# A written-out stream for the attention stage: merged value groups, a new tail, and a head that reduces all of quad 0 before its first scores

## The chip, the cores and the metric

One NeuronCore of a Trainium2 chip runs the whole program. Times are device microseconds (us) from start to end of one execution; the profile's span runs from the first to the last instruction. Engines: TensorE (PE) multiplies matrices, VectorE (DVE) and ScalarE (ACT) work element by element, GpSimd (POOL) does small side work, SyncE (SP) issues the transfers of one DMA queue.

## The reference

A block for 1024 tokens of width 512: half a gated feed-forward (width 1376), attention with 32 heads of 16, half a feed-forward again, each on a layer-normalised input.

```python
x = x + 0.5 * ffn(layernorm(x))
h = layernorm(x)
q, k, v = split(clip(h @ w_qkv.T, -8, 8)); q, k = layer_norm(q), layer_norm(k)
scores = where(causal, q @ k.T / 4 + slope[h] * (j - i), -inf)   # per head
x = x + (softmax(scores) @ v) @ w_out.T
x = x + 0.5 * ffn(layernorm(x))
```

## The kernel before

Every product of 32-bit numbers is made in three passes of two-part operands (`three_pass`, high and low parts), except the values. The program is feed-forward, projections of q, k and v, attention, output projection, feed-forward. All waits are semaphores written by hand, and each engine does its instructions in the order in which they are written.

**Attention in quads.** The 32 heads are done four at a time: quads 0 to 7. Per quad there are
- 18 **units** (`max_unit`): a pair of 128x512 score blocks on PE, of which DVE (`reduce_unit`, L1150) takes row maxima. A unit near the diagonal also gets four small mask matmuls;
- the **chain of maxima** (`split_max`, `max_turn`, `copy_max`, `move_max`): DVE joins the maxima, splits them in two parts, PE transposes them (L707), DVE copies them (L1157), SP sends them to memory and back (L488, L492), into two extra rows of the quad's operand `rows`;
- 20 **scores** (`scores`, L732): the same products again, transposed and with the maximum as extra rows, so that ACT can take `exp` at once (L935);
- 12 **values** (`values`, L757): probabilities times v, summed in bank 7, and two **outputs** (`read_outputs`, `out_turn`, `store_outputs`).

Units, scores, the transposes and the outputs share PSUM banks 0 to 6 in a ring, two banks for a unit or a score. `FILLS` works out beforehand which bank each takes and for which earlier reader it waits.

**The order of before.** `ORDER` and `ORDER_0` give 12 places of letters (s score, m unit of the next quad, v value, o output, T transpose of the maxima). One table serves every quad, and the units of quad s+1 lie among the scores of quad s. Each place has at most one value. A value runs one group behind its scores, and `probs` has three buffers.

**The head.** The normalised q and k, in parts, go to memory (`qk_scr`, L478) in four transfers of 2 MB, one for two token tiles. From there 12 transfers load the rows of one quad (`load_rows`, L461, L465): for quad 0 once for the first 512 tokens (after the second `qk_scr` transfer) and once for the others (after the fourth). PE meanwhile projects v: 32 `project_v` steps of three matmuls (4 for each of 8 tiles). The 18 units of quad 0 lie among the last 12 of these steps; the sixth unit is the first that needs the second half of the tokens (`rows_in[0]`).

**The tail.** After the last scores come the output projections (`attn_turn`, `attn_round`, `attn_rest`, `out_project`, `add_attn`), the first of them ahead of the end of quad 7, the other seven after it, with the layer norm for the second feed-forward among them.

Of the kernel before, what the change touches and what calls it, by code (L numbers as in the profile page):

```python
# [59 lines left out]
RING = 3  # L60

FFN_RAW = 3 * D

# [56 lines left out]
LAG = 6  # L120
# [8 lines left out]
def order_of(s):  # L129

    if s < 0:
        return [[("max", 0, k) for k in range(len(FIRST_UNITS))]]
    places, units, outs = [], iter(range(len(UNITS))), iter(range(2))
    for p, letters in enumerate(ORDER if s else ORDER_0):
        g, u = (s, p - LAG) if p >= LAG else (s - 1, p - LAG + NG)
        before = (g, u - 1) if u else (g - 1, NG - 1)
        i, place = 0, []
        for what in letters:
            if what == "s" and 0 <= g < NQ:
                place.append(("score", g, u, i))  # L140
                i += 1
            elif what == "v" and 0 <= before[0] < NQ:
                place.append(("value",) + before)
            elif what == "m" and s < NQ - 1:
                place.append(("max", s + 1, next(units)))
            elif what == "T" and s < NQ:
                place.append(("maxT", s))
            elif what == "o" and s > 0:
                place.append(("out", s - 1, next(outs)))
        places.append(place)  # L150
    return places
# [8 lines left out]
def banks_of(s, score):  # L160
    if s == NQ:
        return (1, 4, 5, 6) if score else (0,)
    return (0, 1, 2, 3) if s < 0 else (0, 1, 2, 3, 4, 5, 6)
# [21 lines left out]
def fills():  # L185
    last = {bank: (0, 0) for bank in range(7)}
    table, at, used, read = {}, {}, 0, 0
    for s in range(-1, NQ + 1):
        for what in (w for place in order_of(s) for w in place if w[0] != "value"):
            score = what[0] == "score"  # L190
            ring = banks_of(s, score)
            first = at.get(ring, 0)
            at[ring] = first + (2 if score or what[0] == "max" else 1)
            taken = sorted(ring[i % len(ring)] for i in range(first, at[ring]))
            free_a, free_b = (max(last[bank][i] for bank in taken) for i in range(2))
            if score:
                table[what] = taken, free_a, free_b, read + 1
                for bank in taken:
                    read += 1
                    last[bank] = 0, read  # L200
            else:
                used += 1
                table[what] = taken, free_a, free_b, used
                for bank in taken:
                    last[bank] = used, 0
    return table


FILLS = fills()
EARLY_FROM = 5  # L210


def macaron_block(nc, x_in, w_ffn, w_qkv, w_out, ln_w, ln_b, ident_in, steps_in, mask_in, floor_in,
                  bias_q, bias_k, out):
    ctx = ExitStack()
    with ctx:
# [35 lines left out]
        maxp = place("maxp", [P, 2, 2, NT * PLACES], F32)  # L252
        qk_stat = place("qk_stat", [P, 2, 2, 6], F32)
# [17 lines left out]
        maxv = place("maxv", [P, 2 * NT * 2], F32, A + 20 * KB + 512)  # L271
        max_parts = place("max_parts", [P, 2, PARTS, 2 * NT * 2], F32R, A + 21 * KB)
# [27 lines left out]
        qk_ps, qkT_ps = [bank[0:2], bank[2:4]], bank[6:8]  # L300
        v_ps = bank[4:6]
        o_ps = bank[7]
        proj_ps, attnT_ps = bank[4:6], bank[2:4]
        lnT_ps[4] = [bank[i] for i in (6, 1, 7, 0)]


# [1026 lines left out]
```

## Time and profile before

| | us |
|---|---|
| median of three runs | 762.83 (762.75 to 763.78) |
| the profiled execution's own time | 765.62 |
| its span | 763.8 |
| PE busy in the span | 729.2 (95%) |
| DVE, ACT busy | 451.0, 345.8 |
| mean granted PE clock | 0.973 |

The difference of 1.8 between own time and span lies outside the first and last instruction. PE is busy nearly throughout, but the profile counts a matmul as busy also while the clock is at half, so busy shares alone do not tell how much work was done.

### The profile page before, as it was taken

To read this page: it belongs to the slowest core of one execution; us is meant where nothing else is said; L and a number is where in the kernel's file an instruction comes from. 1 tells how busy PE (TensorE), PEld (TensorE's weight loads), DVE (VectorE), ACT (ScalarE), POOL (GpSimd) and SP (SyncE) were. 2 spreads that over 40 slices of the span, in tenths; PEclk is the share of its full clock that TensorE was granted. 3 is DMA by queue.
4 is the path that set the end of the run, shared out by engine and by line. 5 is a ranking of instruction groups with operands and counts; after the bars stand their busy time and mean duration, and the time that the engine had idled before them with its cause. 6 is when DMAs were issued, how large, how long until landed. Compare 5 with 4: busy or idle time off the path is not lost.

```text
span 763.8 us, 12118 instructions
## 1 busy us (share of the span) xinstructions
PE 729.2 (95%) x4472; PEld 504.7 (66%) x4472; DVE 451.0 (59%) x627; ACT 345.8 (45%) x637; POOL 40.4 (5%) x73
## 2 busy tenths in 40 slices
PE   4999999999999969899999999998999999999998
PEld 3788887888887845444444444443587888888886
DVE  5734456454678647878788788860277434443343
ACT  3433323443255620266776676777534333333331
POOL 4100001000112120000000000000011000000000
PEclk9999999999999995699999999999999999999999
DMA  8222632223013575415415315001002232232241
GB/s 315 66 101 82 248 123 84 82 85 121 1 56 111 176 253 86 73 24 94 80 20 94 71 27 96 5 3 44 1 2 83 86 120 82 83 117 90 82 137 55
DMA packets 23868, 67.99 MB, mean 89 GB/s; under 512 B 2932, under 2 KB 12148, under 8 KB 23364
## 3 DMA queue, kind: packets, MB, share of 16 engines
q1 hardware_dynamic: 23824, 67.39, 29.9%
q8 instruction: 29, 0.48, 0.3%
q14 instruction: 15, 0.12, 0.1%
HBM read 56.63 MB, written 12.06 MB: 90 GB/s over the span
## 4 chain that ended last, share of the span: by engine, by line
PE 87%; DVE 6%; ACT 3%; DMA 2%; issue 1%; SPq 1%; ACTq 0%; DVEq 0%
PE ring_ps L555 20%; PE ring_ps L557 20%; PE ring_ps L556 20%; PE ring_ps L757 9%; PE ring_ps L732 6%; PE ring_ps L692 6%; DVE maxp L1150 4%; PE ring_ps L741 2%; PE ring_ps L699 2%; ACT probs L935 1%; PE ring_ps L714 1%; PE ring_ps L663 1%; DMA qk_scr<-parts 1%; DMA raw<-w_ffn 1%; PE ring_ps L566 1%
## 5 line engine op out<-in xcount | busy, mean ns | idle before, releaser
L935 ACT ACTIVATE probs<-ring_ps 128x512 f32<-128x512 f32 (+2 forms) x320 | 155.1, 562 | 112.8 <-PE ring_ps L741 97.2
L1150 DVE TENSOR_REDUCE maxp<-ring_ps 128x2 f32<-128x1024 f32 (+5 forms) x163 | 173.0, 1097 | 40.0 <-PE ring_ps L699 19.9
L555 PE MATMUL ring_ps<-xnT_hi,gu_hi 128*128 128x512 f32 x352 | 140.6, 399 | 3.0 <-DVE xnT_lo L987 2.7
L557 PE MATMUL ring_ps<-xnT_hi,gu_lo 128*128 128x512 f32 x352 | 139.9, 398 | 0.0
L556 PE MATMUL ring_ps<-xnT_lo,gu_hi 128*128 128x512 f32 x352 | 139.9, 397 | 0.0
L1028 DVE TENSOR_TENSOR hid<-ring_ps,silu 128x512 f32<-128x512 f32 x44 | 30.4, 691 | 100.5 <-PE ring_ps L557 95.0
L757 PE MATMUL ring_ps<-probs,v_aug 128*32 128x512 f32 (+3 forms) x768 | 83.8, 508 | 3.3 <-ACT oT L915 2.6
L692 PE MATMUL ring_ps<-rows 52*128 52x512 f32 (+3 forms) x384 | 75.8, 435 | 11.3 <-DMA rows<-bias_scr 6.4
L856 ACT ACTIVATE hid_hi<-hid 128x512 fp32r<-128x512 f32 x44 | 27.8, 632 | 129.2 <-DVE hid L1028 129.2
L555 PEld LDWEIGHTS ring_ps<-xnT_hi,gu_hi 128*128 128x128 f32 x352 | 66.8, 190 | 20.2 <-DVE xnT_lo L987 3.1
L557 PEld LDWEIGHTS ring_ps<-xnT_hi,gu_lo 128*128 128x128 f32 x352 | 66.7, 190 | 16.2
L556 PEld LDWEIGHTS ring_ps<-xnT_lo,gu_hi 128*128 128x128 f32 x352 | 66.8, 190 | 15.9
L732 PE MATMUL ring_ps<-rows 54*128 54x512 f32 (+3 forms) x384 | 73.9, 421 | 2.5 <-DVE maxp L1150 1.3
L732 PEld LDWEIGHTS ring_ps<-rows 54*128 54x128 f32 x384 | 34.8, 189 | 55.1 <-DVE maxp L1150 22.7
L555 PE MATMUL ring_ps<-dn_hi,hid_hi 128*128 128x512 f32 x176 | 68.9, 391 | 0.6 <-DVE xnT_lo L987 0.6
L556 PE MATMUL ring_ps<-dn_lo,hid_hi 128*128 128x512 f32 x176 | 68.7, 390 | 0.0
L557 PE MATMUL ring_ps<-dn_hi,hid_lo 128*128 128x512 f32 x176 | 68.7, 390 | 0.0
L995 DVE TENSOR_TENSOR gu_lo<-raw,gu_hi 128x1024 fp32r<-128x1024 f32 x44 | 53.9, 1224 | 13.4 <-ACT gu_hi L831 13.2
L692 PEld LDWEIGHTS ring_ps<-rows 52*128 52x128 f32 x384 | 35.9, 202 | 33.8 <-issue 14.0
L995 DVE TENSOR_TENSOR dn_lo<-raw,dn_hi 128x512 fp32r<-128x512 f32 x44 | 30.4, 691 | 40.5 <-ACT dn_hi L831 40.5
L831 ACT ACTIVATE gu_hi<-raw 128x1024 fp32r<-128x1024 f32 x44 | 46.2, 1049 | 11.8 <-DMA raw<-w_ffn 11.8
L1033 DVE TENSOR_TENSOR hid_lo<-hid,hid_hi 128x512 fp32r<-128x512 f32 x44 | 30.5, 693 | 32.7 <-ACT hid_hi L856 32.7
(83 smaller groups left out, 814.0 us busy)
## 6 DMA issues: line engine op xcount, KB each, us to landing
raw<-w_ffn SPq DMA_DIRECT2D x44, 768.0 KB, 4.3
qk_scr<-parts SPq DMA_DIRECT2D x4, 2048.0 KB, 7.3
rows<-qk_scr SPq DMA_DIRECT2D x28, 256.0 KB
rows<-qk_scr SPq DMA_DIRECT2D x36, 128.0 KB
raw_qkv<-w_qkv SPq DMA_DIRECT2D x1, 3072.0 KB, 11.2
x_tok<-x SPq DMA_DIRECT2D x8, 256.0 KB, 5.2
y<-x_tok SPq DMA_DIRECT2D x8, 256.0 KB, 3.6
xn<-w_out SPq DMA_DIRECT2D x1, 1024.0 KB, 4.8
```

The lines of the kernel that those rows point to most:

```text
L555: pe.matmul(dst, a_hi, b_hi, start=start, stop=False)
L556: pe.matmul(dst, a_hi, b_lo, start=False, stop=False)
L557: return pe.matmul(dst, a_lo, b_hi, start=False, stop=stop)
L692: ins = pe.matmul(ps[a][:, c:c + width], rows[slot][own, 0, j, t * P:(t + 1) * P], rows[slot][own, 1, j, key:key + width], start=c == 0, s ...
L732: ins = pe.matmul(ps[a][:, c * width:(c + 1) * width], rows[slot][own, 1, j, kt * P:(kt + 1) * P], rows[slot][own, 0, j, q0:q0 + width], s ...
L757: ins = pe.matmul(o_ps[VW * h:VW * (h + 1), q0 - b * HALF:HALF], v_aug[:, kt, c:c + VW], probs[:, u % 3, h, 0:(b + 1) * HALF - q0], start= ...
L831: act.activation(dst, src, ACT.Copy).then_inc(w_hi, 1)
L935: act.activation(dst, src, ACT.Exp).then_inc(probs_done, 1)
L995: dve.tensor_tensor(dst, src, hi.bitcast(F32), ALU.subtract).then_inc(w_lo, 1)
L1028: dve.tensor_tensor(hid[:, slot, :], up_ps[slot][:, :], silu[:, slot, :], ALU.mult).then_inc(hid_done, 1)
L1033: dve.tensor_tensor(hid_lo[:, slot, :], hid[:, slot, :], hid_hi[:, slot, :].bitcast(F32), ALU.subtract).then_inc(hid_lo_done, 1)
L1150: ins = dve.reduce_max(dst, src, AX_X)
```

## The change

The places are replaced by one string of letters for all engines (`HEAD`, six times `STEP`, `LAST`), which `stream()` turns into one list `ORDER`. PE, ACT and DVE each walk this list and do their part of each item. With it come these edits:
- **head**: the v steps (V) are items too. Units of quad 0 begin after 16 V instead of 20 and lie one by one among the last 16. The maxima of quad 0 are joined and sent in two pieces (`chain(0)` for tokens 0 to 511, `chain(1)` for the others), so there are nine transposes instead of eight. The fourth `qk_scr` transfer is cut into quad 0's quarter (`quad0_out`) and the rest; the load of quad 0's second half waits for the quarter alone. SP does the first chain's transfers ahead of `load_rows(1)`. Eight units of quad 1, instead of seven, come ahead of the first score;
- **steps**: values stand in pairs (vv) four times per quad; `probs` has five buffers; a wait for a count that an earlier wait on PE already covers is left out;
- **tail**: four output projections (a, p) lie among the scores of quad 7, and four after it;
- the last feed-forward tile works on its 96 true rows instead of 128.

```diff
+HEAD = ("VVVV r VVVV q VVVV r VVVV mVmVmVmVmjV mVmVmTmVmVmVm mVmVmVmVm mVV "
+        "jmmTmmmmmm smsm smsmv smv smv smsmv smsmv ")
+STEP = ("sjmsosvsmmsvTsmsmssmmsmvsmsmvvssmsmvvmsmvvsmsmvvsmmsvo")
+LAST = ("ssvssvjTssosvsssssvvvssvssosvvvvssosasvvsapssapsspssvvvasspvvvo")
-ORDER = ("smsmv", "ssomvT", "ssmv", "smsmv", "smvm", "sv", "smsmv", "smvosm", "smv", "smv", "smsmv", "smmsv")
-ORDER_0 = ("mmTmmmmm", "", "", "", "", "", "smsmv", "smsmv", "smmv", "smv", "smsmv", "smsmv")
...
+def chain(c):
+    if c < 2:
+        return 0, slice(c * HALF, (c + 1) * HALF)
+    return c - 1, slice(0, S)
...
-        probs = place("probs", [P, 3, QH, HALF], F32, B + 48 * KB)
+        probs_of = [place(f"probs{i}", [P, QH, HALF], F32, where + i * 8 * KB)
+                    for i, where in enumerate((B + 48 * KB,) * 3 + (xnT_at - 8 * KB,) * 2)]
...
+                last = j == NT // 2 - 1
+                for n, landed in ((slice(0, 1), quad0_out), (slice(1, DT), parts_out[j % 2])) if last else \
+                        ((slice(0, DT), parts_out[j % 2]),):
+                    sp.dma_start(qk_scr.rearrange("n c p r t -> r n (c p) t")[:, n, :, j * 2 * P:(j + 1) * 2 * P],
+                                 parts[:, j % 2, n].bitcast(F32).rearrange("r n c p t -> r n (c p) t")
+                                 ).then_inc(landed, 16)
...
+            sp.wait_ge(parts_out[0], 16 * NT // 4)
+            sp.wait_ge(quad0_out, 16)
             load_rows(0, slice(HALF, S))
+            move_max(0)
             load_rows(1)
+            sp.wait_ge(parts_out[1], 16 * NT // 4)
             sp.wait_ge(v_clipped, NT)
-            for s in range(NQ):
-                move_max(s)
+            for g in range(NQ):
+                move_max(g + 1)
...
+            def wait_read(n):
+                if n > waited["probs_done"]:
+                    pe.wait_ge(probs_done, n)
+                    waited["probs_done"] = n
...
+                if k == 0 and g == 0:
+                    pe.wait_ge(rows_early, 16 * n_rows_dma)
+                if k == (0 if g else EARLY):
+                    pe.wait_ge(rows_in[g % SLOTS], 16 * n_rows_dma * (g // SLOTS + 1))
...
+                if (g, u, i) == (0, 0, 0):
+                    pe.wait_ge(max_first, 2 * 16)
+                elif (u, i) == (0 if g else HT, 0):
+                    pe.wait_ge(max_in[slot], 2 * 16 * (g // SLOTS + 1))
...
-                pe.wait_ge(probs_done, exps_to(g, u + 1))
+                wait_v()
+                wait_read(exps_to(g, u + 1))
...
-            for t in range(1, NT):
+            attn_turn(EARLY_OUT)
+            for t in range(EARLY_OUT, NT):
                 if t + 1 < NT:
                     attn_turn(t + 1)
+                ln_turn(4, t - EARLY_OUT)
                 out_project(t)
```

How the instructions move, as the built programs have them. First PE in the head, before, from the fifth unit of quad 0 (256 columns) to the seventh; `wv` with `xnT` is a v step:

```order
L692 MATMUL ring_ps<-rows0_94 128x256 [waits ring_a_used]
L692 MATMUL ring_ps<-rows0_94 128x256 x3
L699 MATMUL ring_ps<-mask_57,steps_56 128x2x128 x4
L692 MATMUL ring_ps<-rows0_94 128x512 [waits ring_a_used,rows_in0]
L692 MATMUL ring_ps<-rows0_94 128x512
L555 MATMUL ring_ps<-wv_hi_89,xnT_hi_50 128x512
L556 MATMUL ring_ps<-wv_lo_90,xnT_hi_50 128x512
L557 MATMUL ring_ps<-wv_hi_89,xnT_lo_51 128x512
L692 MATMUL ring_ps<-rows0_94 128x512 [waits ring_a_used,v_clipped]
```

The same place after the change:

```order
L747 MATMUL ring_ps<-rows0_94 128x256 [waits ring_a_used]
L747 MATMUL ring_ps<-rows0_94 128x256 x3
L754 MATMUL ring_ps<-mask_57,steps_56 128x2x128 x4
L587 MATMUL ring_ps<-wv_hi_89,xnT_hi_50 128x512 [waits v_clipped]
L588 MATMUL ring_ps<-wv_lo_90,xnT_hi_50 128x512
L589 MATMUL ring_ps<-wv_hi_89,xnT_lo_51 128x512
L747 MATMUL ring_ps<-rows0_94 128x512 [waits ring_a_used,rows_in0]
L747 MATMUL ring_ps<-rows0_94 128x512
L587 MATMUL ring_ps<-wv_hi_89,xnT_hi_50 128x512
L588 MATMUL ring_ps<-wv_lo_90,xnT_hi_50 128x512
L589 MATMUL ring_ps<-wv_hi_89,xnT_lo_51 128x512
```

The wait for the second half of the rows (`rows_in0`) now has one v step between it and the fifth unit; counted over the whole head it stands behind 21 v steps instead of 23.

SP's queue around the last `qk_scr` transfer and the loads of quads 0 and 1, before (the eleven transfers that follow the first of each load are left out):

```order
L478 DMA qk_scr<-parts_78 128x16x256 [waits part1_done,parts_out1]
L461 DMA rows0_94<-qk_scr 32x2x512 [waits parts_out1,parts_out0]
...
L461 DMA rows1_95<-qk_scr 32x2x1024
...
L488 DMA max_scr<-maxT_83 64x128 [waits ring_a_used,v_clipped]
L492 DMA rows0_94<-max_scr 2x2048 [waits max_out]
```

And after:

```order
L504 DMA qk_scr<-parts_81 128x4x256 [waits part1_done,parts_out1]
L504 DMA qk_scr<-parts_81 128x12x256
L483 DMA rows0_94<-qk_scr 32x2x512 [waits quad0_out,parts_out0]
...
L515 DMA max_scr<-maxT_68 64x128 [waits ring_a_used]
L519 DMA rows0_94<-max_scr 2x2x512 [waits max_out]
...
L483 DMA rows1_95<-qk_scr 32x2x1024
...
L515 DMA max_scr<-maxT_68 64x128 [waits ring_a_used,v_clipped,parts_out1]
```

The load of quad 1's rows has moved behind the first chain's transfers, which wait for a transpose that PE does three units after the `rows_in0` wait.

PE in a step, before, at the end of one quad and the first score of the next (`max_in1`):

```order
L757 MATMUL ring_ps<-probs_98,v_aug_54 32x384 [waits probs_done]
L757 MATMUL ring_ps<-probs_98,v_aug_54 32x384 x3
L692 MATMUL ring_ps<-rows2_96 128x512 [waits probs_done,ring_a_used]
L692 MATMUL ring_ps<-rows2_96 128x512
L732 MATMUL ring_ps<-rows0_94 128x128 [waits probs_done,ring_a_used]
L732 MATMUL ring_ps<-rows0_94 128x128 x3
L741 MATMUL ring_ps<-steps_56,mask_57 128x256 x4
L757 MATMUL ring_ps<-probs_98,v_aug_54 32x256 [waits probs_done]
L757 MATMUL ring_ps<-probs_98,v_aug_54 32x256 x3
L732 MATMUL ring_ps<-rows1_95 128x512 [waits probs_done,ring_a_used,max_in1]
```

And after, from the first score of a quad (`max_in3`) to the first pair of values:

```order
L784 MATMUL ring_ps<-rows3_97 128x512 [waits ring_a_used,max_in3]
L784 MATMUL ring_ps<-rows3_97 128x512
L793 MATMUL ring_ps<-steps_56,mask_57 128x128 x4
L747 MATMUL ring_ps<-rows0_94 128x512 [waits probs_done]
L747 MATMUL ring_ps<-rows0_94 128x512
L754 MATMUL ring_ps<-mask_57,steps_56 128x128 x4
L784 MATMUL ring_ps<-rows3_97 128x512 [waits probs_done,ring_a_used]
L784 MATMUL ring_ps<-rows3_97 128x512
L747 MATMUL ring_ps<-rows0_94 128x512 [waits probs_done]
L808 MATMUL ring_ps<-probs2_100,v_aug_54 32x512 x4
L808 MATMUL ring_ps<-probs3_101,v_aug_54 32x384 x4
```

The values of the old quad now come in pairs behind the first scores of the new one, and without a wait of their own.

## Rows read from the trace of the kernel before

**Rows 1.** Windows by stage: busy us (instructions) per engine, PE clock, DMA share, GB/s.
```profile
286.43:303.20 16.77, 16.77 (x50) 8.51 (x50) 11.52 (x11) 0.00 (x0) 0.00 (x0) 0.50 0.60 98
309.40:327.10 17.70, 15.80 (x97) 8.05 (x99) 13.57 (x16) 3.92 (x8) 0.00 (x0) 0.52 0.60 97
335.80:509.10 173.30, 169.37 (x1738) 79.91 (x1734) 143.37 (x174) 120.98 (x252) 0.00 (x0) 1.00 0.30 54
509.10:548.20 39.10, 34.60 (x324) 13.75 (x321) 4.63 (x13) 31.03 (x66) 0.00 (x0) 0.96 0.07 23
548.20:574.80 26.60, 26.60 (x140) 22.26 (x139) 18.23 (x32) 8.59 (x14) 3.74 (x8) 1.00 0.00 1
```

**Rows 2.** Timeline, PE, head: start us, us, engine line op [idle before <-releaser].
```profile
274.15 0.55 PE L692 MATMUL ring_ps<-rows 52*128 52x128 f32 x4
...
275.76 0.55 PE L692 MATMUL ring_ps<-rows 52*128 52x128 f32 x4
...
279.68 0.39 PE L699 MATMUL ring_ps<-mask,steps 64*128 64x256 bf16 x4
...
286.43 0.80 PE L692 MATMUL ring_ps<-rows 52*128 52x512 f32 x2 [6.35 <-DMA rows<-bias_scr]
...
288.73 0.79 PE L692 MATMUL ring_ps<-rows 52*128 52x512 f32 x2
...
309.41 0.55 PE L692 MATMUL ring_ps<-rows 52*128 52x128 f32 x4 [1.60 <-DVE v_aug L1120]
```

**Rows 3.** Timeline, SP's DMA issues, head.
```profile
277.78 0.79 SPq L461 DMA_DIRECT2D rows<-qk_scr  x2
...
284.72 0.90 SPq L461 DMA_DIRECT2D rows<-qk_scr  x2
...
313.01 0.52 SPq L488 DMA_DIRECT2D max_scr<-maxT  x1
...
314.86 0.53 SPq L492 DMA_DIRECT2D rows<-max_scr  x2
```

**Rows 4.** The chain that ended last, the fourth `qk_scr` transfer: start us, us, what.
```profile
270.57 7.14 DMA qk_scr<-parts
```

**Rows 5.** Windows in the head, for the DMA share and GB/s (columns as in rows 1).
```profile
272.00:277.00 5.00, 5.00 (x36) 3.23 (x35) 2.32 (x3) 0.27 (x1) 0.00 (x0) 1.00 1.09 387
...
298.00:300.00 2.00, 2.00 (x6) 0.91 (x5) 2.00 (x4) 0.00 (x0) 0.00 (x0) 0.50 0.00 0
```

**Rows 6.** Timeline, PE, one quad of the steady stage.
```profile
392.72 0.61 PE L757 MATMUL ring_ps<-probs,v_aug 128*32 128x512 f32 x4
393.26 0.50 PE L732 MATMUL ring_ps<-rows 54*128 54x512 f32 x2
...
394.55 0.45 PE L692 MATMUL ring_ps<-rows 52*128 52x512 f32 x2
394.93 1.07 PE L757 MATMUL ring_ps<-probs,v_aug 128*32 128x512 f32 x8
395.93 0.73 PE L732 MATMUL ring_ps<-rows 54*128 54x512 f32 x4
...
398.89 0.33 PE L707 MATMUL ring_ps<-ident,max_parts 128*128 128x128 f32 x1
...
406.49 0.50 PE L692 MATMUL ring_ps<-rows 52*128 52x512 f32 x2
406.82 0.34 PE L732 MATMUL ring_ps<-rows 54*128 54x128 f32 x4
...
407.90 0.50 PE L732 MATMUL ring_ps<-rows 54*128 54x512 f32 x2
```

**Rows 7.** Timeline, all engines, the end of quad 7.
```profile
546.54 0.43 PE L757 MATMUL ring_ps<-probs,v_aug 128*32 128x128 f32 x8
546.73 1.29 DVE L1196 TENSOR_TENSOR aT_lo<-ring_ps,aT_hi 128x512 fp32r<-128x512 f32 x2 [8.49 <-ACT aT_hi L920]
...
548.84 0.42 DVE L1208 TENSOR_TENSOR attn<-ring_ps,rsum 128x256 f32<-128x256 f32 x1
```

More of the change, by code:

```diff
@@ L59 @@
 SLOTS = 4
-RING = 3
+N_PROBS = 5
+EARLY_OUT = 4
 FFN_RAW = 3 * D
+F_LAST = F - (FT - 1) * P
 RAW_FFN = (0, 2 * FT)
@@ L187, in fills @@
     table, at, used, read = {}, {}, 0, 0
[L188 to L205, printed above, removed]
+    order = stream()
@@ new lines, in fills @@
+    v_end, last_from = order.index(("project_v", NT - 1, DT - 1)), len(order) - sum(c != " " for c in LAST)
+    for place, what in enumerate(order):
+        score = what[0] == "score"
+        if what[0] not in ("score", "max", "maxT", "out"):
+            continue
+        ring = RING_FIRST if place < v_end else RING if place < last_from else RING_LAST[score]
+        first = at.get(ring, 0)
+        at[ring] = first + (2 if score or what[0] == "max" else 1)
+        taken = sorted(ring[i % len(ring)] for i in range(first, at[ring]))
+        free_a, free_b = (max(last[bank][i] for bank in taken) for i in range(2))
+        if score:
+            table[what] = taken, free_a, free_b, read + 1
+            for bank in taken:
+                read += 1
+                last[bank] = 0, read
+        else:
+            used += 1
+            table[what] = taken, free_a, free_b, used
+            for bank in taken:
+                last[bank] = used, 0
@@ L807, in _ @@
-            for s in range(-1, NQ + 1):
-                step(s)
-            for t in range(1, NT):
+            for what, *of in ORDER:
+                if what == "project_v":
+                    project_v(*of)
+                elif what == "qk_turn":
+                    qk_turn(*of)
+                elif what == "score":
+                    scores(*of)
+                elif what == "value":
+                    values(*of)
+                elif what == "max":
+                    max_unit(*of)
+                elif what == "maxT":
+                    max_turn(*of)
+                elif what == "out":
+                    out_turn(*of)
+                elif what == "attn":
+                    attn_turn(*of)
+                elif what == "project":
+                    out_project(*of)
@@ L845, in round_down, with step @@
                     hi_of(dn_hi[:, slot, :], raw[:, rs, 2 * D:])
-                def step(k, parity, more=True):
+                def step(k, parity, more=True, rows=P):
                     slot = (k0 + parity) % 2
@@ L881, in ffn @@
                                            ACT.Copy).then_inc(wqkv_hi_done, 1)
-                step(FT - 1, 0, more=b == 0)
+                step(FT - 1, 0, more=b == 0, rows=F_LAST)
             ffn(0, 0)
@@ L1065, in ffn @@
                                               ALU.subtract).then_inc(wqkv_lo_done, 1)
-                step(FT - 1, 0, more=b == 0)
+                step(FT - 1, 0, more=b == 0, rows=F_LAST)
             def add_y(n, b):
```

348 lines of the change are left out of this document (162 added, 186 removed).

## The prediction

> **What bounds the kernel now.** I read the windows by stage first. From 335.8 to 509.1 six quads run alike in 173.3 us, 28.9 each; PE is busy 169.37 of it at full clock, DVE 143.37, ACT 120.98 [rows 1]. So PE's own order and its short waits set the pace, with DVE not far behind: 143.37 / 6 = 23.9 per quad. From 548.2 to 574.8 PE streams without a gap [rows 1]. The two places that leave PE idle or slow are the head and the end of quad 7, and there the timelines tell why.
>
> In the head PE has done the fifth unit by 280.1 and then waits 6.35 us for the second half of quad 0's rows [rows 2]. The fourth `qk_scr` transfer is issued at 270.57 and lands 7.14 later, at 277.7 [rows 4]; only then, at 277.78, does SP begin its twelve row loads, which take it until 284.72 [rows 3]; the last lands just ahead of 286.43. When PE starts again, its clock is at half, 1.2 GHz of 2.4, and stays there for the 16.77 us to 303.2 [rows 1], though its matmuls are back: a v step with a unit takes 288.73 - 286.43 = 2.30 instead of 275.76 - 274.15 = 1.61 [rows 2]. After a wait of 1.60 ahead of the first unit of quad 1 [rows 2], the clock is at half once more in nearly all of the next 17.7 us [rows 1].
>
> **Head, step by step.** *Arrival.* Two v steps fewer stand ahead of the sixth unit. A v step costs 1.61 less what a unit takes; I take 0.7 to 0.9. PE comes to the wait near 278.4 instead of 280.1.
>
> *Release.* Quad 0's quarter is a fourth of the 2 MB. The engines move 387 GB/s then [rows 5], so the other three quarters are 1.57 MB / 387 GB/s = 4.1 us, and the quarter lands near 277.7 - 4.1 = 273.6 (bounds: 272.4, a quarter of the 7.14 after the issue, and 277.7, no gain). From SP's first row load to the release it was 286.43 - 277.78 = 8.65; most is SP's issuing, and the rows' data, which lie in the same queue behind the three quarters until 277.7, have time to catch up while SP still issues. Release: 273.7 + 8.65 = 282.4, 4.0 earlier.
>
> *The clock.* The wait shrinks from 6.35 to 282.4 - 278.4 = 4.0. Since 1.60 was enough in one place, I take it that the clock falls here too and is half for as long as before, 16.8 us.
>
> *To the first unit of quad 1.* Before: 309.41 - 286.43 = 22.98. Two v steps more now lie in it (1.2 each, between the full and the half price of pitch less unit) and the first chain's transpose (0.35); the wait of 1.60 for v goes, as quad 1 starts in banks 0 to 3, which v doesn't use. 22.98 + 2.4 + 0.35 - 1.6 = 24.1, so 306.5.
>
> *Quad 1's rows.* This is what SP's moved order can cost. `load_rows(1)` stood right behind quad 0's load, began at 284.72 [rows 3], and the queue was empty by 298.0 [rows 5]: 13.3. Now it follows the first chain: the transpose comes two pitches and a unit after the release, 282.4 + 2 x 2.30 + 0.8 = 287.8; the copy waits for a reduction and ends near 289.5; out to memory 314.86 - 313.01 = 1.85, the two issues back 0.53 [rows 3]: 291.9. Plus 13.3: 305.2, 1.3 ahead of 306.5. Hidden, but only just.
>
> Head: 309.41 - 306.5 = 2.9 gained. From there to 335.8 both versions do the rest of quad 1's 18 units under DVE (13.57 busy of 17.7, [rows 1]); first scores now don't wait for the maxima, but PE is then held by the reductions anyway, so I count nothing. Bounds: a clock that stays up gives a transpose at 282.4 + 2 x 1.61 + 0.7 = 286.3, rows of quad 1 at 303.7, gain 5.7. A clock at half until 309: the 4.6 us that ran at full speed cost 2 more, the two v steps 1.9 each: loss 1.
>
> **Steps.** A value of 512 columns takes 395.93 - 394.93 = 1.00 to the next score, and its second half 393.26 - 392.72 = 0.54 of it, so a half that is followed by another value's half takes 0.46: a pair saves 0.08 at the seam. Ahead of a value a unit takes 394.93 - 394.55 = 0.38, ahead of a score 406.82 - 406.49 = 0.33 [rows 6]: 0.05, and I allow up to 0.17 behind units with masks. So 0.13 to 0.25 for each of four pairs; with 0.23, being nearer to the masked units which most of the pairs follow, 0.92 per quad and 5.5 over six. The waits that are left out I count at nothing: they sit in PE's queue while the matmul ahead still streams. Bounds: zero, if the longer runs of units and scores between values make PE wait for DVE as much as the pairs save; and, were PE's small waits to go too, a fifth of the distance to DVE's 23.9 (1.0 per quad) on top, 11.5.
>
> **Tail.** From 509.1 to 574.8 there are 65.7 us, in which PE is busy 34.60 + 26.60 = 61.2 and idle 4.5 [rows 1]; the clock 0.96 over 39.1 costs about 1.6, so the work is 59.6. Ten seams in `LAST` save 10 x 0.23 = 2.3: 57.3. Idle that must come: after the last value the outputs' chain is bare, as the early projections are used up. It took 549.26 - 546.54 = 2.7 to the stored output; transposes, ACT's copy and DVE's remainder follow, each near 1.29 / 2 = 0.65 [rows 7]; 4.7 in all, of which PE fills about 2.2 with transposes: 2.5 idle. Before the first early projection ACT has more to do than PE; I give that 3.4 (of the 4.5 before). 57.3 + 5.9 = 63.2, gain 2.5. Bounds: 5.9 idle less 3.4 gives 5.9 gained; 4.5 + 4.7 idle gives a loss of 0.8.
>
> The 96 rows of the last tile change no streamed column: nothing.
>
> **Sum.** 2.9 + 5.5 + 2.5 = 10.9 off the profiled execution's 765.62: 754.7. That execution lies 2.8 above the median of the three, 762.83, and the change is to be compared with the median: **752.0**. A measurement of this kernel can tell about 0.2%, 1.5 us, from no change.
>
> **Rivals.** *The clock is not lost, or comes back soon after the release.* For it: the wait is a third shorter. Against: 1.60 us cost the clock before, and 16.77 us of v steps and units did not bring it back [rows 1, 2]. Head 5.7, and steps that also lose some waits, say 8: with 2.5, 16 gained, 747. The Trainium skill, "TensorE: Matmul & The Clock Gate", section "Part 1: The HAM clock gate", says that "the default state is throttled, and activity releases the throttle". By that rule taken simply the half-clock stretch after the release would be short and the time would be this rival's; the trace's 16.77 us at half with PE counted busy speak against it.
>
> *The chain of maxima is no longer covered (slower).* Before, the transpose at 398.89 has until 407.90 [rows 6], 9.0, ahead of the next quad's first score. In `STEP` there are five scores, five units and one value between: at 0.33 for a plain one and some 0.5 for one with masks, and 1.00 for the value, about 5.4, and up to 1 more where DVE holds the units. The chain needs 0.3 for the transpose, a copy behind up to one reduction (0.3 to 1.5), 1.85 out, 0.53 issue and, an estimate from the way out, 1.85 back: 4.8 to 6.0. If it comes 1.0 late in each quad, six quads lose 6, more than the pairs save; all gains together, 10.9 / 6, are gone at 1.8 late. For it: 9.0 shrinks to about 6. Against: at the middle of both it just fits.
>
> *The steps gain little.* Pairs leave DVE without a finished unit for some 2 us, then five units come in one run, which DVE, at up to 23.9 / 18 = 1.3 a unit, does in 6.6 and PE with the scores in about 4.5; what the seams save comes back as waits. Head 2.9, steps 0, tail 1: 759.
>
> *Quad 1's rows come later than 306.5* because the queue is busy with the quarters: every us late is a us lost, at most about 3: 755.
>
> **Chances.** My forecast, 748 to 756: 0.50. The better clock, 740 to 748: 0.20. Small gains, 756 to 761.3 (steps or quad 1's rows): 0.17. Within 1.5 of 762.83: 0.05. Slower, mainly the uncovered chain: 0.08. Faster in all 0.87. A range of 743 to 760 leaves out about 0.08 below and 0.12 above; the forecast's own range is 748 to 756.
>
> **What would show it.** In the head: the wait for `rows_in0` ends near 282.4 with the clock at half soon after; the first unit of quad 1 stands near 306.5, and the wait ahead of it names a unit's bank or nothing, not a transfer. In the steps: 28.0 per quad, values two by two with 0.46 per half, and no wait of the first score on `max_scr`. In the tail: projections among the scores, PE idle about 2.5 after the last value, 63 us from the last quad's middle to the feed-forward. I would be wrong by much if the clock stood up in the head, or if the first score of each quad waited for its maxima.

## The result, and the profile after

| | median us | runs | to the kernel before |
|---|---|---|---|
| before | 763.37 (761.83 to 764.82) | 10 | |
| changed | 758.43 (756.35 to 761.1) | 10 | 0.9932, 95% 0.9916 to 0.9948 |

The change gains 4.9 us; I had forecast 10.9. The profiled execution took 756.98 with a span of 755.2, mean PE clock 0.975. 758.43 lies in the range of "Small gains", to which I had given 0.17, but for neither of the two reasons named there. Taken stage by stage, the sum I had made is not just too large: it names the wrong places.

Windows of the changed kernel, by stage (columns as in rows 1); the first row is a stretch of the first feed-forward:

```profile
50.00:100.00 50.00, 50.00 (x222) 41.04 (x221) 20.83 (x25) 16.88 (x24) 0.00 (x0) 1.00 0.43 159
...
279.19:303.38 24.19, 22.92 (x86) 11.76 (x87) 17.73 (x23) 0.00 (x0) 0.00 (x0) 0.67 0.43 75
303.38:312.25 8.87, 6.80 (x41) 3.82 (x42) 8.24 (x12) 0.00 (x0) 0.00 (x0) 0.62 0.23 52
312.25:330.64 18.39, 17.53 (x137) 7.99 (x138) 14.07 (x15) 11.46 (x22) 0.00 (x0) 0.72 0.44 74
330.64:504.00 173.36, 165.13 (x1739) 81.39 (x1736) 140.84 (x172) 121.49 (x252) 0.00 (x0) 1.00 0.31 54
504.00:550.60 46.60, 44.06 (x368) 23.67 (x370) 12.07 (x27) 31.26 (x66) 2.40 (x6) 1.00 0.07 20
550.60:569.43 18.83, 15.87 (x96) 12.97 (x89) 11.48 (x20) 7.95 (x13) 0.79 (x2) 1.00 0.00 1
```

The same stretch of the feed-forward in the kernel before, and its tail as one window:

```profile
50.00:100.00 50.00, 50.00 (x218) 40.58 (x217) 19.82 (x24) 16.88 (x24) 0.00 (x0) 1.00 0.41 157
509.10:574.77 65.67, 61.17 (x462) 35.97 (x459) 22.86 (x45) 39.59 (x80) 3.74 (x8) 0.97 0.04 14
```

The six steps take 173.36 where they took 173.30 [rows 1]; the tail, 504.0 to 569.43, takes 65.43 where it took 65.67. But in 50 us of a feed-forward, with PE busy throughout and the clock full in both, PE now does 222 matmuls instead of 218. No instruction of that stage was changed in number or order (the last tile's rows excepted).

The two profiled executions differ by more than the medians: 765.62 - 756.98 = 8.64. Of these, 5.3 lie ahead of the fourth `qk_scr` transfer and 3.3 in the second feed-forward. Part of the 5.3 is chance: the first gate matmuls followed each other every 0.43 us until 19.7 us in the kernel before, and every 0.23 us from their start at 13.6 in the changed one; in x2, below, with the operands in the old place and a quick start, the fourth transfer is issued at 268.51 instead of 270.57. So the 4.9 of the medians is the figure to go by.

The head of the changed kernel: the chain that ended last at quad 0's quarter, then SP's first and last row-load groups, PE's first rows after its waits, and ScalarE's table load for the exp (start us, us, engine line op [idle before <-releaser]); they answer to [rows 2 to 4]:

```profile
265.23 3.46 DMA qk_scr<-parts
```
```profile
268.76 1.57 SPq L483 DMA_DIRECT2D rows<-qk_scr  x2
...
276.62 0.75 SPq L487 DMA_DIRECT2D rows<-bias_scr  x1
```
```profile
279.19 0.80 PE L747 MATMUL ring_ps<-rows 52*128 52x512 f32 x2 [6.32 <-DMA rows<-bias_scr]
...
303.38 0.56 PE L747 MATMUL ring_ps<-rows 52*128 52x128 f32 x4 [0.35 <-DVE maxp L1199]
305.71 0.45 PE L762 MATMUL ring_ps<-ident,max_parts 128*128 128x128 f32 x1 [1.30 <-DVE max_parts L1228]
```
```profile
313.62 1.28 ACT L990 ACT_TABLE_LOAD   x1 [47.98 <-PE ring_ps L793]
```

Since the whole kernel has moved, I count from the issue of the fourth `qk_scr` transfer: 270.57 before [rows 4], 265.23 now. The release of the sixth unit came 286.43 - 270.57 = 15.86 after it, now 279.19 - 265.23 = 13.96: 1.9 earlier. PE came 279.19 - 6.32 - 265.23 = 7.64 after it, before 286.43 - 6.35 - 270.57 = 9.51: also 1.9 earlier, so the wait is as long as it was. The first unit of quad 1 comes 38.15 after it instead of 38.84; the steps begin 65.41 after it instead of 65.2. Nothing is left of the head's gain.

### The profile page after: what moved, and what is told of

It is laid out like the page before. It is cut to its first block, busy times and chain, and to the rows that moved or that the text cites. A ratio compares the mean times of both kernels' runs of the same rounds, so it can differ in the third digit from the quotient of the medians.

```text
span 755.2 us, 11954 instructions
## 1 busy us (share of the span) xinstructions
PE 714.8 (95%) x4473; PEld 501.9 (66%) x4473; DVE 450.8 (60%) x637; ACT 345.9 (46%) x637; POOL 39.7 (5%) x73
## 4 chain that ended last, share of the span: by engine, by line
PE 85%; DVE 6%; ACT 4%; SPq 2%; DMA 2%; issue 1%; DVEq 0%; ACTq 0%
PE ring_ps L587 19%; PE ring_ps L588 19%; PE ring_ps L589 19%; PE ring_ps L808 9%; PE ring_ps L784 6%; PE ring_ps L747 6%; DVE maxp L1199 4%; ACT probs L990 2%; PE ring_ps L754 1%; PE ring_ps L793 1%; PE ring_ps L769 1%; DMA raw<-w_ffn 1%; PE ring_ps L690 1%; PE ring_ps L598 1%; SPq L483 1%
## 5 line engine op out<-in xcount | busy, mean ns | idle before, releaser
L587 PE MATMUL ring_ps<-xnT_hi,gu_hi 128*128 128x512 f32 (+1 forms) x352 | 137.6, 391 | 3.1 <-DVE xnT_lo L1036 1.9
L589 PE MATMUL ring_ps<-xnT_hi,gu_lo 128*128 128x512 f32 (+1 forms) x352 | 137.2, 390 | 0.0
L588 PE MATMUL ring_ps<-xnT_lo,gu_hi 128*128 128x512 f32 (+1 forms) x352 | 137.1, 390 | 0.0
L587 PEld LDWEIGHTS ring_ps<-xnT_hi,gu_hi 128*128 128x128 f32 (+1 forms) x352 | 65.2, 185 | 19.6 <-issue 2.9
L589 PEld LDWEIGHTS ring_ps<-xnT_hi,gu_lo 128*128 128x128 f32 (+1 forms) x352 | 65.2, 185 | 14.8
L588 PEld LDWEIGHTS ring_ps<-xnT_lo,gu_hi 128*128 128x128 f32 (+1 forms) x352 | 65.3, 185 | 14.5
L587 PE MATMUL ring_ps<-dn_hi,hid_hi 128*128 128x512 f32 (+1 forms) x176 | 68.8, 391 | 0.5 <-DVE xnT_lo L1036 0.4
L588 PE MATMUL ring_ps<-dn_lo,hid_hi 128*128 128x512 f32 (+1 forms) x176 | 68.6, 390 | 0.0
L589 PE MATMUL ring_ps<-dn_hi,hid_lo 128*128 128x512 f32 (+1 forms) x176 | 68.6, 390 | 0.0
L1082 DVE TENSOR_TENSOR hid_lo<-hid,hid_hi 128x512 fp32r<-128x512 f32 (+1 forms) x44 | 30.5, 693 | 32.7 <-ACT hid_hi L901 32.7
```

Of the source, the lines that this page charges most:

```text
L587: pe.matmul(dst, a_hi, b_hi, start=start, stop=False)
L588: pe.matmul(dst, a_hi, b_lo, start=False, stop=False)
L589: return pe.matmul(dst, a_lo, b_hi, start=False, stop=stop)
L1082: dve.tensor_tensor(hid_lo[0:rows, slot, :], hid[0:rows, slot, :], hid_hi[0:rows, slot, :].bitcast(F32), ALU.subtract).then_inc(hid_lo_don ...
```

## Experiments

All ratios are to the kernel before, run beside each kernel. "Other result" marks kernels that do not compute what the reference does.

| run | edit | median us | ratio, 95% |
|---|---|---|---|
| x1_before_moved | before, three small tiles moved | 756.89 | 0.9910 (0.9877 to 0.9942) |
| x2_after_back | changed, the three tiles back | 763.09 | 0.9990 (0.9967 to 1.0012) |
| x6_pad128 | before, 128 B of padding | 757.79 | 0.9938 (0.9905 to 0.9971) |
| x7_pad1024 | before, 1024 B of padding | 765.58 | 1.0022 (0.9997 to 1.0048) |
| x3_old_steps | changed, old order of steps | 759.30 | 0.9938 (0.9911 to 0.9965) |
| x4_half_max | changed, reductions halved (other result) | 749.85 | 0.9834 (0.9793 to 0.9875) |
| x11_cheap_new | changed, both readers cheap (other result) | 736.40 | one run |
| x12_cheap_old | x3, both readers cheap (other result) | 744.92 | one run |
| x9_spread | x5, units spread out | 773.03 | 1.0096 (1.0063 to 1.0129) |
| x8_undivided | changed, fourth transfer whole | 760.71 | one run |
| x5_v_in_wait | changed, v steps in the wait, two smaller edits | 749.68 | 0.9821 (0.9793 to 0.9848) |
| x10_parts_off | x5, `parts` off the 512 | 748.76 | 0.9789 (0.9761 to 0.9818) |

### Where the 4.9 us come from: the place of the operands

The diff holds one thing that I had passed over: the small tiles `maxv`, `max_parts` and `maxT` no longer lie inside region A, but ahead of it. Regions A and B, with the weights of both feed-forwards and of the projections, so begin 1152 bytes later in each partition: at 91648 = 179 x 512 instead of 90496 = 176 x 512 + 384.

**x1_before_moved**: the kernel before with only this.
```diff
         maxp = place("maxp", [P, 2, 2, NT * PLACES], F32)
+        maxv = place("maxv", [P, 2 * NT * 2], F32)
+        max_parts = place("max_parts", [P, 2, PARTS, 2 * NT * 2], F32R)
+        maxT = place("maxT", [PARTS * 2 * NT * 2, P], F32)
...
-        maxv = place("maxv", [P, 2 * NT * 2], F32, A + 20 * KB + 512)
-        max_parts = place("max_parts", [P, 2, PARTS, 2 * NT * 2], F32R, A + 21 * KB)
-        maxT = place("maxT", [PARTS * 2 * NT * 2, P], F32, A + 22 * KB)
```


> The kernel before with one edit: the three small tiles of the maxima (1152 bytes per partition) are placed ahead of the two big operand regions, as in the changed kernel, which moves every feed-forward, projection and output operand by 1152 bytes. Theory A (the gain comes from where the operands lie): gate and up matmuls follow each other at 227 ns instead of 233, the second feed-forward takes 185.7 us instead of 189.0, and the time is about 758. Theory B (the gain comes from the stream): 763, with 233 ns.

**x2_after_back**: the changed kernel with the three tiles placed behind region B, so that A and B stand where they stood.
```diff
-        maxv = place("maxv", [P, 2 * NT * 2], F32)
...
         aT_lo = place("aT_lo", [P, 2, DT, P], F32R, B + 4 * KB)
+        maxv = place("maxv", [P, 2 * NT * 2], F32)
...
```


> The changed kernel with the three small tiles placed behind the two big regions, so that these lie where they lay before. Theory A: 233 ns per gate and up matmul again and a time within 1.5 us of 763. Theory B: 758, as the stream is untouched.

The kernel before gains 5.6 us by the move alone (756.89 against 762.5 beside it), and the changed kernel without it gains nothing (0.9990). The new stream, head and tail are together worth no measurable time; the placement is worth all of it. The second feed-forward shows it by itself, here from its first gate matmul to the end, in the kernel before, x1, x2 and the changed kernel:

```profile
574.77:763.84 189.07, 185.58 (x809) 150.13 (x807) 83.98 (x112) 61.68 (x90) 3.08 (x8) 1.00 0.28 95
```
```profile
569.21:754.72 185.51, 182.01 (x809) 150.18 (x807) 83.98 (x112) 61.68 (x90) 3.09 (x8) 1.00 0.28 96
```
```profile
573.63:762.71 189.08, 185.59 (x809) 148.90 (x807) 83.98 (x112) 61.65 (x90) 3.09 (x8) 1.00 0.27 95
```
```profile
569.43:755.20 185.77, 182.28 (x809) 148.92 (x807) 83.97 (x112) 61.64 (x90) 3.08 (x8) 1.00 0.29 96
```

The same 809 matmuls take 189.1 with the regions in the old place and 185.5 to 185.8 in the new one, whatever the stream. Two paddings ahead of region A say what about the placement counts:

```diff
+        region(128)
         A = region(40 * KB)
```
**x6_pad128**, as above; **x7_pad1024**, the same with 1024.


> The kernel before with 128 bytes per partition left empty ahead of region A, so that regions A and B begin at a multiple of 512 bytes as in the changed kernel (there they moved by 1152: 384 beyond a multiple of 512 before, 0 after). Theory G (what counts is the alignment to 512 bytes): gate and up matmuls go from 233 to 227 ns apart, the whole kernel to 756 to 758. Rival G2 (what counts is the distance to other tiles or the particular shift of 1152): 233 ns, 762 to 764.

> The kernel before with 1024 bytes left empty ahead of region A: a shift nearly as large as that of the changed kernel, which leaves the regions 384 bytes beyond a multiple of 512. Theory G (alignment to 512 bytes): nothing changes, 233 ns, 762 to 764. Rival G2 (any shift of about 1 KB helps, by the distance between the tiles): 227 ns and 756 to 758.

The first feed-forward in x6_pad128, then in x7_pad1024 (line, engine, operation, tiles, shapes, count | busy us, mean ns):

```profile
L556 PE MATMUL ring_ps<-xnT_hi,gu_hi 128*128 128x512 f32 x160 | 62.5, 390 | 0.4 <-issue 0.3
...
L556 PE MATMUL ring_ps<-dn_hi,hid_hi 128*128 128x512 f32 x86 | 33.5, 390 | 0.2 <-DVE xnT_lo L988 0.2
```
```profile
L556 PE MATMUL ring_ps<-xnT_hi,gu_hi 128*128 128x512 f32 x160 | 63.3, 396 | 0.2
...
L556 PE MATMUL ring_ps<-dn_hi,hid_hi 128*128 128x512 f32 x82 | 32.1, 391 | 0.2 <-DVE xnT_lo L988 0.2
```

And both as windows, in the same order:

```profile
50.00:100.00 50.00, 50.00 (x223) 41.39 (x222) 20.54 (x26) 17.66 (x25) 0.00 (x0) 1.00 0.42 157
```
```profile
50.00:100.00 50.00, 50.00 (x218) 40.58 (x217) 19.85 (x25) 16.92 (x25) 0.00 (x0) 1.00 0.42 157
```

128 bytes do what 1152 did; 1024 do nothing. So it is the place modulo 512 bytes, not the distance. From start to start, as means over the first feed-forward, gate and up matmuls are 227 ns apart with the regions on a multiple of 512 and 233 ns when they stand 384 beyond one; the down matmuls are 227 and 228. Gate and up multiply `gu` in region A with `xnT`, which lies on a multiple of 512 in every version; the down products have both operands in region A. So the loss shows where one operand is on the multiple and the other is not; why the chip minds was not tried.

### The steps: what became of the pairs

**x3_old_steps**: the changed kernel with the letters of a quad in the old order.
```diff
-STEP = ("sjmsosvsmmsvTsmsmssmmsmvsmsmvvssmsmvvmsmvvsmsmvvsmmsvo")
+STEP = ("jsmsmv ssomvT ssmv smsmv smvm sv smsmv smvosm smv smv smsmv smmsv")
```


> The changed kernel with the letters of its six steps in the order of the kernel before (no pair of values); head, tail, buffers and waits as changed. Theory C (the pairs save about 1 us per quad, and waits for the reductions and exponentials take it back): the six steps stay within 1.5 us of 173.4, and so does the time of the changed kernel. Rival (the pairs pay, something else in the changed steps costs): the steps get longer by 5.5 and the time is 764.

**x4_half_max**: the changed kernel with reductions over half of each block's columns.
```diff
-                    act.activation(dst, src, ACT.Exp).then_inc(probs_done, 1)
+                    act.activation(dst, src, ACT.Exp, scale=0.25).then_inc(probs_done, 1)
...
-                        dst, src = maxp[:, a, pairs[0], places_of(unit)], ps
+                        dst, src = maxp[:, a, pairs[0], places_of(unit)], ps[:, :, 0:256]
...
```


> The changed kernel with each reduction over half of its columns and the exponentials taken of a quarter of their argument (so the maxima and the softmax are not the reference's); every instruction stays, DVE's reductions take about 0.7 us instead of 1.22. Theory C: with DVE out of the way the steps fall from 28.9 per quad towards the 24.5 that PE's best transitions sum to, at most ACT's 20.2 being left as a limit: 25 to 26, so 17 to 23 us in all. Rival (PE's own order is the limit in the steps): 28 to 29 per quad, and only the head gets shorter.

x3's stage takes 172.64 (333.99 to 506.63), 0.7 less than the pairs' 173.36, as theory C said. x4's takes 168.45, a gain of 4.9, far from the 17 or more that a stage bound by VectorE would have given: VectorE is not alone in holding PE. By its number, 28.1 per quad, x4 falls to the rival (PE's own order is the limit, 28 to 29); the two runs with both readers cheap, below, decide against that.

PE's groups over the six steps, before (335.83 to 509.1) and changed (330.64 to 504), columns as above, the last the idle time ahead and who ended it; the lines are values, scores and units:

```profile
L757 PE MATMUL ring_ps<-probs,v_aug 128*32 128x512 f32 (+3 forms) x580 | 62.0, 498 | 0.2
L732 PE MATMUL ring_ps<-rows 54*128 54x512 f32 (+3 forms) x288 | 54.1, 409 | 1.0 <-DVE maxp L1150 0.4
L692 PE MATMUL ring_ps<-rows 52*128 52x512 f32 (+3 forms) x288 | 53.0, 403 | 2.7 <-DVE maxp L1150 1.5 <-ACT probs L935 1.0
```
```profile
L808 PE MATMUL ring_ps<-probs,v_aug 128*32 128x512 f32 (+3 forms) x580 | 57.0, 495 | 0.0
L784 PE MATMUL ring_ps<-rows 54*128 54x512 f32 (+3 forms) x289 | 56.3, 417 | 1.0 <-ACT probs L990 0.7
L747 PE MATMUL ring_ps<-rows 52*128 52x512 f32 (+3 forms) x288 | 48.4, 391 | 7.3 <-DVE maxp L1199 3.5 <-ACT probs L990 3.0
```

The values take 5.0 less (as groups that overlap; PE's busy time as a whole falls by 4.2, from 169.37 [rows 1] to 165.13, and its idle time rises from 3.9 to 8.2). The waits ahead of units rise by 4.6, for VectorE and ScalarE alike. To see whether the 5.0 are real, both readers of the ring were made cheap, with either order:

```diff
+                    if g > 1:
+                        dst, src = dst[..., 0:width // 2], src[..., 0:width // 2]
                     act.activation(dst, src, ACT.Exp, scale=0.25).then_inc(probs_done, 1)
```
(On top of x4's edit, or of x3's and x4's.)


> The changed kernel with both readers of the ring made cheap: VectorE's row maxima go over half of each block's columns (exp then takes a quarter of its argument so that nothing overflows), and from quad 2 on ScalarE takes exp of half the columns only; the result is not the reference's. PE's instructions are unchanged. Theory B (the pairs' gain is real and is lost to waits for the two readers): the idle of PE in the six steps, 8.2 us, goes nearly all, and the stage from 173.4 to 164 to 166; with the reductions alone made cheap it was 168.45. Rival B3 (PE's own order holds the stage): 168 to 169.

> The same cheap readers (row maxima over half the columns, exp of a quarter of its argument and from quad 2 on over half the columns; not the reference's result) in the changed kernel with the old order of the steps, values one by one. Theory B: its idle is 4.2 us, so it comes from 172.6 to 168.5 to 170, and stands 4 to 5 us above the new order under the same readers, which is what the pairs are worth where nothing else holds. Rival B3: the two orders come out within 1 us of each other.

The six steps as one window, x11_cheap_new, then x12_cheap_old:

```profile
325.47:485.38 159.91, 158.92 (x1738) 81.63 (x1734) 85.53 (x171) 89.81 (x252) 0.00 (x0) 1.00 0.34 58
```
```profile
329.16:492.93 163.77, 163.15 (x1739) 78.53 (x1736) 87.94 (x175) 89.21 (x252) 0.00 (x0) 1.00 0.34 57
```

PE's instructions are the same as in the changed kernel and in x3. Where nobody holds PE, the pairs are worth 163.77 - 159.91 = 3.9, or 0.16 for each of 24 seams (theory B said 4 to 5 in all, the rival under 1). With the real readers they are worth -0.7. Both stages came out some 5 us below what I expected: PE's busy time fell too, from 165.13 to 158.92 with the same matmuls. The groups of values, scores and units, each matmul taken for itself, are nearly as long as they were (57.0, 55.6 and 47.4 in x11 against 57.0, 56.3 and 48.4 above). So the matmuls did not run faster but started sooner after one another: part of what the profile counts as busy PE was waiting.

**x9_spread** (on top of x5, below) tried to keep the gain by laying units and scores out one by one, with six pairs:
```diff
-STEP = ("sjmsosvsmmsvTsmsmssmmsmvsmsmvvssmsmvvmsmvvsmsmvvsmmsvo")
+STEP = ("sjmsosmvvTsmsmsmsmvvsmsmsmvvsmsmsmvvssmsmsmvvsmsmsmvvo")
```


> The kernel of x5_v_in_wait with another string for the steps: the same letters per quad (20 s, 18 m, 12 v, 2 o), values in six pairs, and units one by one between scores, never two together. In the changed kernel values are 5.0 us shorter over six quads than before (57.0 busy against 62.0) and units wait 7.3 instead of 2.7. Theory B (the seams' gain comes back as waits because units and scores now come in runs, for whose banks VectorE and ScalarE are late): spread out, the wait ahead of units falls to 2 to 4 us, the stage from 173.4 to 168 to 170, and the whole kernel to 745 to 748. Rival B2 (the waits go with the values' pairs themselves, in which no unit and no score is made, whatever the spacing): 172 to 175 us for the stage, 748 to 751 in all.

Both theories missed: the stage takes 197.15 (323.86 to 521.01), at a mean clock of 0.97. Its waits (who waits for whom: us in total, times, longest):

```profile
PE ring_ps L785 <- DVE maxp L1201: 12.1, 24, 0.7
PE ring_ps L809 <- ACT oT L964: 10.4, 12, 1.0
```

The units' own wait did fall, from 7.3 to 2.4. But scores now wait 12.1 for the units ahead of them in the ring, and the second value of a pair waits for ScalarE's copy of bank 7 wherever a pair straddles the end of a half: 12 times, 10.4 in all, which the singles of `STEP` had avoided. PE's idle time rises from 8.2 to 26.6 (170.54 busy of 197.15). So this order did not bring the gain back. Since it brought two waits of its own, it does not tell whether the runs of units were what lost it; that it is lost to the two readers stands (x11, x12).

### The head

**x8_undivided**: the fourth transfer in one piece.
```diff
-                for n, landed in ((slice(0, 1), quad0_out), (slice(1, DT), parts_out[j % 2])) if last else \
+                for n, landed in ((slice(0, DT), parts_out[j % 2]),) if last else \
...
-            sp.wait_ge(quad0_out, 16)
+            sp.wait_ge(parts_out[1], 16 * NT // 4)
             load_rows(0, slice(HALF, S))
...
```


> The changed kernel with the fourth qk_scr transfer in one piece, and quad 0's second load waiting for all of it; nothing else differs. Theory Q (the cut brings the release forward by 2 us, since the issues of the row loads slow down while the other three quarters move): the wait for rows_in0 ends 1.5 to 2.5 us later, measured from the issue of the fourth transfer, with twelve issues in 6.9 us instead of 8.6, and the first unit of quad 1 stands as much later. Rival Q2 (the cut brings the full 4 us that the quarter lands earlier): 4 us later. Rival Q3 (nothing): within 0.5 us.

```profile
265.49 8.65 DMA qk_scr<-parts
```
```profile
283.04 0.79 PE L746 MATMUL ring_ps<-rows 52*128 52x512 f32 x2 [9.91 <-DMA rows<-bias_scr]
```

Release 17.55 after the issue, against 13.96 with the cut: in this pair the cut is worth 3.6, near the 4 of the rival. But x3, whose head is that of the changed kernel, has its release 15.15 after the issue (280.52 - 265.37), and by that the cut is worth 2.4, near the theory; the runs do not decide between the two. Also, the whole transfer takes 8.65 here, 7.14 before [rows 4]: the cut first has to make up for that. The rate tells why. Middle of the fourth transfer, in x7_pad1024 (`parts` 384 bytes beyond a multiple of 512), in x6_pad128 (on a multiple), the last column GB/s:

```profile
273.00:275.00 2.00, 2.00 (x16) 1.19 (x15) 1.77 (x2) 0.00 (x0) 0.00 (x0) 1.00 1.09 387
```
```profile
269.00:271.00 2.00, 2.00 (x15) 0.97 (x13) 1.54 (x2) 0.00 (x0) 0.00 (x0) 1.00 1.04 346
```

**x5_v_in_wait** leaves the wait as it is and puts work into it:
```diff
-HEAD = ("VVVV r VVVV q VVVV r VVVV mVmVmVmVmjV mVmVmTmVmVmVm mVmVmVmVm mVV "
+HEAD = ("VVVV r VVVV q VVVV r VVVV mVmVmVmVmjV VVVVVVVVV mVmVmTmmmmmmmmmm "
...
             load_rows(0, slice(HALF, S))
+            load_rows(1)
             move_max(0)
-            load_rows(1)
...
+            act.activation(warm[:, :], lnw[:, 0, 0:1], ACT.Exp)
```


> The changed kernel with three edits in the head: nine more v steps stand between the fifth and the sixth unit of quad 0 (21 before the wait for rows_in0 become 30, the last two follow one by one), SP issues quad 1's row loads ahead of the first chain's transfers, and ACT does one tiny exp right after the copy of wout_hi, so that the table load of 1.28 us comes early. Theory H (PE's own work at half clock fills the head after the release): in the changed kernel 11 v steps and 13 units stand between the release and the first unit of quad 1, 24.19 us; with the nine v steps moved into the 6.3 us in which PE stood idle, 13 units at DVE's 1.23 each, two pieces of the chain's work and no more remain, about 18: six us less there, the first exp 1.28 earlier, whole kernel 751 to 753. Rival H2 (DVE or the rows of quad 1 hold the stretch): still 23 to 24 us, at most 1 us gained, 757 to 758. Rival H3 (the v steps that follow each other wait for DVE's clips, so that PE comes to the wait later than its release): the sixth unit 1 to 3 us later, and 755 to 757.

```profile
281.18 0.50 PE L748 MATMUL ring_ps<-rows 52*128 52x512 f32 x2 [1.17 <-DMA rows<-bias_scr]
```
```profile
281.18:295.55 14.37, 11.39 (x59) 5.50 (x60) 13.83 (x16) 0.00 (x0) 0.00 (x0) 0.76 0.61 113
295.55:306.17 10.62, 7.64 (x44) 4.18 (x43) 10.02 (x14) 0.00 (x0) 0.00 (x0) 0.50 0.19 44
```

From the release to the first unit of quad 1: 14.37 instead of 24.19, where I had expected about 18. The clock still falls (0.76, then 0.50), but what is left is units, and those VectorE paces: busy 13.83 of 14.37. The nine v steps had cost PE's time at half clock; in the wait they cost nothing. By the two ratios that is 8.5 us less than the changed kernel. The three edits were not run apart, but the stretch that lost 9.8 us lies ahead of the table load, and no unit in it waited for quad 1's rows in the changed kernel.

**x10_parts_off** adds to it the other half of the placement:
```diff
+        region(512)
         A = region(40 * KB)
...
-        parts = place("parts", [P, 2, DT, 2, PARTS, 2 * P], F32R, A)
+        parts = place("parts", [P, 2, DT, 2, PARTS, 2 * P], F32R, A - 128)
```


> The kernel of x5_v_in_wait with the tile parts (the source of the qk_scr transfers) placed 128 bytes ahead of region A, so that it begins 384 bytes beyond a multiple of 512 as in the kernel before, while every other tile of the two regions stays at its multiple of 512. Theory D (the placement that speeds the matmuls slows the transfer out of parts: 348 GB/s instead of 387 in the runs so far): a whole qk_scr transfer lands in 7.1 to 7.5 us instead of 8.3, quad 0's quarter in 2.9 instead of 3.5 to 4.2; the matmuls stay at 227 ns; the sixth unit no longer waits for a transfer, 1 us less, 748 to 749.5. Rival D2 (the rate goes by something else that differs between those kernels): the transfers stay at 8.3 and the time at 749.7.

The fourth transfer's middle again:
```profile
271.00:273.00 2.00, 2.00 (x15) 1.27 (x12) 1.64 (x2) 0.00 (x0) 0.00 (x0) 1.00 1.09 387
```

387 GB/s is back, with the matmuls still 227 ns apart, and PE reaches the sixth unit (281.08, 13.71 after the issue, where x5 took 14.92) without a wait. A whole `qk_scr` transfer lands in 7.7 us instead of 8.3 and the quarter in 3.3 instead of 4.2, short of the 7.1 to 7.5 and 2.9 of theory D. The runs of x10 (747.89 to 751.82) and of x5 (748.89 to 751.79) overlap, so the gain of about 1 us is seen in the trace and is not clear of noise in the times. This is the fastest version with the reference's result, 10.9 us below the changed kernel by the ratios.

The Trainium skill, "DMA: Bandwidth & Descriptors", "How a descriptor splits into AXI transactions", has a piece that begins off a multiple of 256 bytes fetch from the multiple below it and pay for what it doesn't use. `parts` off the multiple would then be the slower one. Here it is the faster, 387 against 346 to 350; the measurement decides.

## Why the prediction was wrong, step by step

- **What was left out.** The sum (head, steps, tail) had no term for the tiles that moved. The placement is the whole measured gain: 5.6 by x1, 5.1 by x6, and 0.999 without it (x2). This is the step that failed first: I read the diff for instructions and waits, and took addresses for bookkeeping.
- **Head, -2.9 forecast, -0.7 measured at quad 1's first unit and nothing at the start of the steps.** Right: the arrival 1.7 earlier (1.9), the clock falling after the release, 24.1 us from there to quad 1's first unit (24.19), no wait there for quad 1's rows. The step that failed is *Release*: 4.0 earlier forecast, 1.9 measured (0.7 in x3, with the same head). The quarter landed 3.46 after its issue, not 3.0: the slower transfer out of `parts` (2.92 in x2, where `parts` stands as before). And from SP's first row load to the release it took 279.19 - 268.76 = 10.43, not 8.65: I had taken the issues to cost the same while three quarters still move, but the first alone took 1.57 instead of 0.79 [rows 3], and all twelve 8.6 instead of 6.9 (6.9 again in x8, which has no cut). "I count nothing" from quad 1 on failed too: 27.26 instead of 26.4, with the eighth unit, a bare wait of 1.30 for the transpose (1.02 before), and the table load of 1.28, which had stood hidden at 270.99 and now comes when the first score is ready. x2 tells what the head does without the slower transfer:

```profile
281.38 0.79 PE L747 MATMUL ring_ps<-rows 52*128 52x512 f32 x2 [5.09 <-DMA rows<-bias_scr]
```

  The release comes 281.38 - 268.51 = 12.87 after the issue there, 3.0 earlier than before. Yet the clock then stood at half for 27.3 and 13.7 us, where it was 20.5 and 17.1 before, and the steps began 66.4 after the issue, 1.2 later than before.
- **The clock.** The stretch at half clock after the release, which I took to be "half for as long as before", is no constant. It lasted 20.5 us in the changed kernel and 27.3 in x3, whose head is the same; the way from the release to quad 1's first unit took 27.66 there instead of 24.19. In x7, whose instructions are those of the kernel before, it lasted 10.2, where that kernel had 20.5. First the changed kernel, then x3, then x7:

```profile
274.87:295.35 20.48, 15.24 (x35) 7.37 (x35) 10.13 (x13) 0.00 (x0) 3.45 (x1) 0.50 0.39 77
```
```profile
277.36:304.66 27.30, 23.22 (x66) 11.68 (x66) 15.05 (x19) 0.00 (x0) 2.00 (x1) 0.50 0.41 75
```
```profile
282.76:293.00 10.24, 7.25 (x17) 3.56 (x17) 4.96 (x5) 0.00 (x0) 0.00 (x0) 0.50 0.89 160
```

  So 24.19 against my 24.1 owes something to chance, and such a difference is about as large as the spread of the changed kernel's runs, 4.7 us. The rival that had the clock back soon fell in the changed kernel and in x3: PE was counted busy for 23.22 of x3's 27.30 us at 1.2 GHz. x7 shows that a stretch half as long as that of the kernel before does occur; what decides its length was not tried. The rule of the Trainium skill that was weighed there ("TensorE: Matmul & The Clock Gate", "Part 1: The HAM clock gate": activity releases the throttle) is not borne out by x3 in its simple reading.
- **Steps, -5.5 forecast, 0 measured.** The seam was sized well: 5.0 less in the values, 3.9 with cheap readers, or 0.16 a seam, where I took 0.23 of a range from 0.13 to 0.25. What failed is taking the forecast from PE's row alone. "PE's own order and its short waits set the pace" was wrong by about 9 us: with cheap readers the old order takes 163.77 instead of 172.64 (x12, x3). The rival "the steps gain little" described this, but named VectorE alone; x4 gave back 4.9 of the 13.5 that x11 gave back.
- **Tail, -2.5 forecast, -0.2 measured.** The idle was right: 2.54 + 2.96 = 5.5 of the two windows, 5.9 forecast, and 2.96 after the last value, 2.5 forecast. The work was not: PE busy 59.93 instead of 57.3. Before, it was 61.17 at a clock of 0.97, and the full clock alone accounts for about the 1.2 between them. The seams do show in the values' own row, before and changed:

```profile
L757 PE MATMUL ring_ps<-probs,v_aug 128*32 128x512 f32 (+3 forms) x156 | 18.1, 534 | 3.1 <-ACT oT L915 2.6 <-ACT probs L935 0.5
```
```profile
L808 PE MATMUL ring_ps<-probs,v_aug 128*32 128x512 f32 (+3 forms) x152 | 14.3, 497 | 0.0
```

  That row falls by 3.8 (a part of it the clock's), but PE's idle time rises from 4.5 to 5.5, and nothing of the seams is left in the stage. Why was not tried.
- **Uncovered chain of maxima** (slower): no first score waits for `max_scr` in the trace. **96 rows**: nothing, as forecast.

So the direction, to which I had given 0.87, was right by luck: the kernel got faster for a reason that the forecast does not contain.

## What to carry to other kernels

Before costing a reordering, list what else the diff moves, addresses of operands among them: two operands placed differently modulo 512 bytes cost 2.5% of every gate and up matmul here, and 128 bytes of padding gave it back. An engine that is busy 98% of a stage is not proven to be its bound; making its readers cheap showed 9 and 13 us of waiting where the rows of waits named 2.8 and 7.2. And where a wait and a fall of the clock can't be removed, move work into the wait: that, with two smaller edits, was worth 8.5 us, more than the whole change.

## What the runs showed of the hardware that was not expected

- A 512-column matmul every 227 ns or every 233 ns, by the place of one operand modulo 512 bytes (x6, x7); the six steps did not change with it (173.38 in x2, 173.36 in the changed kernel).
- The opposite preference in a transfer: 2 MB out of `parts` ran at 387 GB/s from 384 bytes beyond a multiple of 512, and at 346 to 350 from a multiple (x6, x7, x8, x10).
- SP's first issue of a pair of row loads took 1.57 to 1.59 where the rest of an earlier transfer was still under way (changed, x2, x3, x5, x10), and 0.79 where it had landed (before, x8).
- The granted clock stood at half for 20.5 us in one run and 27.3 in another of the same head (changed, x3), and for 20.5 and 10.2 in two runs of the old one (before, x7).
